# A node pass whose centring and bias addition move from VectorE to TensorE and PSUM

## The diff under test

TensorE forms the centred rows in PSUM: the identity times `nx`, plus a matrix of -1/48 on the diagonal times the row sums, spread over the features. It also forms the second-layer rows plus bias in PSUM: the identity times the bias rows, plus the identity times the rows in `wt`. VectorE and ScalarE read the two results there; `nd` is gone, the squares get a pair of buffers for each of the two sums, and the row sums get two buffers. VectorE now works on three chunks in turn. The eight PSUM banks become slices of one tensor.

```diff
+                    nc.vector.tensor_scalar(minus_mean[:, :], ident[:, :], -1.0 / F, None, ALU.mult)
...
+            HR = ROWS // 2
+            ps1, ps2 = ([banks[0:HP, 4 * k + 2 * b:4 * k + 2 * b + 2, 0:HR * F] for b in range(2)] for k in range(2))
...
                     def body(i, s, end=None):
                         part(load, i, s, 0, end)
+                        part(lambda *at: root(*at, s_v1, s_s1, nu1, ns1, c2[0:HP, :]), i, s, 4, end)
+                        part(lambda *at: root(*at, s_v3, s_s3, nu3, ns3, 1.0 / F), i, s, 5, end)
+                        part(lambda *at: root(*at, s_v2, s_s2, nv2, ns2, 1.0, eps_keep), i, s, 4, end)
+                        part(lambda *at: root(*at, s_v4, s_s4, nv4, ns4, 1.0 / F), i, s, 5, end)
+                        part(lambda *at: square(*at, s_c1, s_q1, nq1, ps1), i, s, 3, end)
                         part(keep_x, i, s, 3, end)
...
                         part(ends_of, i, s, 3, end)
-                        part(lambda *at: square(*at, s_c2, s_q2), i, s, 3, end)
+                        part(lambda *at: square(*at, s_c2, s_q2, nq2, ps2), i, s, 4, end)
...
+                @block.tensor
+                def _(pe):
+                    def center(i, s):
+                        n, b = i * U + s, s % 2
+                        pe.wait_ge(s_nx[s], 32 * i + 32)
+                        wait(pe, s_x2, n - 1)
+                        pe.sem_inc(pe_turn, 1)
+                        for h in range(2):
+                            nc.tensor.matmul(in_rows(ps1[b])[:, h, :, :], ident[0:HP, 0:HP], nx[s][:, h * HR:(h + 1) * HR, :], start=True, stop=False)
+                        pe.wait_ge(s_nm, n + 1)
+                        pe.sem_inc(pe_turn, 1)
+                        for h in range(2):
+                            last = nc.tensor.matmul(in_rows(ps1[b])[:, h, :, :], minus_mean[0:HP, 0:HP], mid(nm[b][:, h * HR:(h + 1) * HR], HR), start=False, stop=True)
+                        last.then_inc(s_c1, 1)
+
+                    def add_bias(i, s):
+                        n, b = i * U + s, s % 2
+                        wait(pe, s_o, n - 1)
+                        pe.sem_inc(pe_turn, 1)
+                        for h in range(2):
+                            nc.tensor.matmul(in_rows(ps2[b])[:, h, :, :], ident[0:HP, 0:HP], bias2c[0:HP, :].unsqueeze(1).to_broadcast([HP, HR, F]), start=True, stop=False)
+                        pe.wait_ge(s_x2, n + 1)
+                        pe.sem_inc(pe_turn, 1)
+                        for h in range(2):
+                            last = nc.tensor.matmul(in_rows(ps2[b])[:, h, :, :], ident[0:HP, 0:HP], wt[s][:, h * HR:(h + 1) * HR, F:2 * F], start=False, stop=True)
+                        last.then_inc(s_c2, 1)
...
-                    def center(i, s):
+                    def total(i, s):
                         n, b = i * U + s, s % 2
                         dve.wait_ge(s_nx[s], 32 * i + 32)
-                        ch[1].turn(n)
-                        ch[1].then(nc.vector.tensor_reduce(nm[:, :], nx[s][:, :, :], AX.X, ALU.add))
-                        nc.vector.scalar_tensor_tensor(out=nd[b][:, :, :], in0=mid(nm[:, :], ROWS), scalar=-1.0 / F, in1=nx[s][:, :, :], op0=ALU.mult, op1=ALU.add).then_inc(s_c1, 1)
+                        wait(dve, s_c1, n - 1)
+                        nc.vector.tensor_reduce(nm[b][:, :], nx[s][:, :, :], AX.X, ALU.add).then_inc(s_nm, 1)
...
-                        nc.vector.tensor_tensor(wt[s][:, :, 2 * F:3 * F], nd[b][:, :, :], mid(nr3[:, :], ROWS), ALU.mult).then_inc(s_x3, 1)
+                        nc.vector.tensor_tensor(split(wt[s][:, :, 2 * F:3 * F]), in_rows(ps2[b]), spread(nr3[:, :]), ALU.mult).then_inc(s_x3, 1)
...
-                        nc.vector.tensor_tensor(no[b][:, :, :], nd[b][:, :, :], mid(nr4[:, :], ROWS), ALU.mult).then_inc(s_o, 1)
+                        nc.vector.tensor_tensor(split(no[b]), in_rows(ps2[b]), spread(nr4[:, :]), ALU.mult).then_inc(s_o, 1)
...
-                        ch[4].then(nc.vector.tensor_tensor(wt[s][:, :, F:2 * F], nd[b][:, :, :], mid(nr2[:, :], ROWS), ALU.mult))
-                        nc.vector.tensor_tensor(nd[b][:, :, :], wt[s][:, :, F:2 * F], bias2c[0:HP, :].unsqueeze(1).to_broadcast([HP, ROWS, F]), ALU.add).then_inc(s_c2, 1)
+                        nc.vector.tensor_tensor(split(wt[s][:, :, F:2 * F]), in_rows(ps1[b]), spread(nr2[:, :]), ALU.mult).then_inc(s_x2, 1)
 
                     def body(i, s, end=None):
-                        part(center, i, s, 0, end)
-                        part(sum3, i, s, 1, end)
-                        part(sum1, i, s, 0, end)
-                        part(third, i, s, 1, end)
-                        part(second, i, s, 0, end)
-                        part(fourth_of, i, s, 1, end)
-                        part(second_rows, i, s, 0, end)
-
-                    drained(dve, body, 1, turns_n)
+                        part(total, i, s, 0, end)
+                        part(sum1, i, s, 1, end)
+                        part(sum3, i, s, 2, end)
+                        part(second, i, s, 1, end)
+                        part(third, i, s, 2, end)
+                        part(second_rows, i, s, 1, end)
+                        part(fourth_of, i, s, 2, end)
+
+                    drained(dve, body, 2, turns_n)
```

More of the change, by code:

```diff
@@ L176, in gnn @@
         lneps = sb("lneps", [P, 1])
+        minus_mean = sb("minus_mean", [P, P])
         eps100 = sb("eps100", [P, 1])
@@ L212, in gnn @@
         cr = slots("cr", [P, T, 3], n=2)
-        bank = [ctx.enter_context(nc.psum_tensor(f"bank{b}", [P, GE], F32)) for b in range(8)]
+        banks = ctx.enter_context(nc.psum_tensor("bank", [P, 8, GE], F32))
+        bank = [banks[:, b, :] for b in range(8)]
         def wide(ps, w, n=T):
@@ L652, in gnn, with split, in_rows, spread @@
             nx = [sc(f"nx{s}", [HP, ROWS, F]) for s in range(U)]
-            no, nd, nq = ([sc(f"{n}{b}", [HP, ROWS, F]) for b in range(2)] for n in ("no", "nd", "nq"))
-            nm, ns1, ns2, ns3, ns4, nr1, nr2, nr3, nr4, nu1, nu2, nv2, nu3, nu4, nv4 = (
-                sc(n, [HP, ROWS]) for n in ("nm", "ns1", "ns2", "ns3", "ns4", "nr1", "nr2", "nr3", "nr4", "nu1", "nu2", "nv2",
+            no, nq1, nq2 = ([sc(f"{n}{b}", [HP, ROWS, F]) for b in range(2)] for n in ("no", "nq1", "nq2"))
+            nm = [sc(f"nm{b}", [HP, ROWS]) for b in range(2)]
+            HR = ROWS // 2
+            ps1, ps2 = ([banks[0:HP, 4 * k + 2 * b:4 * k + 2 * b + 2, 0:HR * F] for b in range(2)] for k in range(2))
+            def split(ap):
+                return ap.rearrange("p (h r) f -> p h r f", h=2)
+            def in_rows(ps):
+                return ps.rearrange("p h (r f) -> p h r f", f=F)
+            def spread(ap):
+                return ap.rearrange("p (h r) -> p h r", h=2).unsqueeze(3).to_broadcast([HP, 2, HR, F])
+            ns1, ns2, ns3, ns4, nr1, nr2, nr3, nr4, nu1, nu2, nv2, nu3, nu4, nv4 = (
+                sc(n, [HP, ROWS]) for n in ("ns1", "ns2", "ns3", "ns4", "nr1", "nr2", "nr3", "nr4", "nu1", "nu2", "nv2",
                                             "nu3", "nu4", "nv4"))
@@ L658, in gnn @@
             s_ow = [scope.sem(f"n_ow{b}") for b in range(2)]
-            (s_c1, s_c2, s_q1, s_q2, s_v1, s_v2, s_v3, s_v4, s_s1, s_s2, s_s3, s_s4, s_x3, s_o, s_pc, s_xc, s_a1, s_a3, s_a4, s_a6, s_a7) = (
-                scope.sem(f"n_{n}") for n in ("c1", "c2", "q1", "q2", "v1", "v2", "v3", "v4", "s1", "s2", "s3", "s4", "x3", "o",
-                                              "pc", "xc", "a1", "a3", "a4", "a6", "a7"))
+            (s_nm, s_x2, s_c1, s_c2, s_q1, s_q2, s_v1, s_v2, s_v3, s_v4, s_s1, s_s2, s_s3, s_s4, s_x3, s_o, s_pc, s_xc, s_a3, s_a4, s_a6, s_a7) = (
+                scope.sem(f"n_{n}") for n in ("nm", "x2", "c1", "c2", "q1", "q2", "v1", "v2", "v3", "v4", "s1", "s2", "s3", "s4", "x3", "o",
+                                              "pc", "xc", "a3", "a4", "a6", "a7"))
             turns_n = CHUNKS // U
@@ L690, in _, with square @@
                 def _(act):
-                    def square(i, s, s_in, s_done):
+                    def square(i, s, s_in, s_done, nq, ps):
                         b = s % 2
                         act.wait_ge(s_in, i * U + s + 1)
-                        nc.scalar.activation(nq[b][:, :, :], nd[b][:, :, :], ACT.Square).then_inc(s_done, 1)
+                        nc.scalar.activation(split(nq[b]), in_rows(ps[b]), ACT.Square).then_inc(s_done, 1)
                     def root(i, s, s_in, s_done, of, to, scale, eps=lneps):
@@ L716, in body @@
                         part(load, i, s, 0, end)
-                        part(keep_x, i, s, 3, end)
[L718 to L722, removed]
+                        part(lambda *at: root(*at, s_v1, s_s1, nu1, ns1, c2[0:HP, :]), i, s, 4, end)
[3 more added lines that the diff above has]
+                        part(lambda *at: square(*at, s_c1, s_q1, nq1, ps1), i, s, 3, end)
+                        part(keep_x, i, s, 3, end)
```

(23 more changed lines are left out.)

## What the kernel has to compute

```python
def _layernorm(x, axis=-1, eps=1e-05):
    m = jnp.mean(x, axis=axis, keepdims=True)
    v = jnp.var(x, axis=axis, keepdims=True)
    return (x - m) / jnp.sqrt(v + eps)
...
x = _layernorm(x + _L0_gnn_ref(x, edge_attr_48, src, dst, L0_gnn_eps), axis=-1)
x = _layernorm(x + _L1_gnn_ref(x, edge_weight, src, dst), axis=-1)
x = _layernorm(x + _L2_gnn_ref(x, edge_weight1, L2_gnn_weight1, L2_gnn_weight2, L2_gnn_bias1, L2_gnn_bias2, src, dst, edge_type_8), axis=-1)
x = _layernorm(x + _L3_gnn_ref(x, L3_gnn_theta_w, L3_gnn_theta_b, L3_gnn_phi_w, L3_gnn_phi_b, src, dst), axis=-1)
```

## The kernel as it stood

| what | value |
|---|---|
| time, median of 3 runs (lowest to highest) | 4204.06 us (4191.04 to 4214.55) |
| the profiled execution: time, span | 4199.09 us, 4197.3 us |
| PE busy | 2460.5 us (59%) |
| DVE busy | 2828.0 us (67%) |
| ACT busy | 1334.0 us (32%) |
| POOL busy | 2753.1 us (66%) |
| mean DMA traffic | 140 GB/s |

### Its profile

The page is one execution under the profiler, slowest core; times in us unless marked ns, Lnnn a source line. Parts: engine busy times, 40 slices in busy tenths (PEclk is TensorE's granted clock), DMA queues, the critical chain, the costliest instruction groups (busy, mean ns, idle before and its releaser), DMA issues. The chain is left out here.

```text
span 4197.3 us, 58139 instructions
## 1 busy us (share of the span) xinstructions
PE 2460.5 (59%) x9282; PEld 1231.1 (29%) x9282; DVE 2828.0 (67%) x7308; ACT 1334.0 (32%) x4703; POOL 2753.1 (66%) x2688
## 2 busy tenths in 40 slices
PE   3730000477775997478564588888873008976554
PEld 2520000233332454222111244444441003333332
DVE  7989999799996787479432477778864225653333
ACT  0023333355553454222110244444431113431111
POOL 4747774577774777577475366667766766647776
PEclk9975555799998999689786698989985559995555
DMA  6947777788886654366322665556642553332111
GB/s 215 405 147 213 220 216 198 188 203 204 203 205 157 186 157 134 90 155 164 79 65 51 136 143 131 136 137 143 142 105 41 156 133 70 73 61 38 37 37 25
DMA packets 513323, 587.90 MB, mean 140 GB/s; under 512 B 222598, under 2 KB 402382, under 8 KB 508182
## 3 DMA queue, kind: packets, MB, share of 16 engines
q1 hardware_dynamic: 365050, 417.75, 33.2%
q0 software_dynamic: 92160, 94.65, 16.3%
q10 hardware_dynamic: 55972, 74.03, 5.7%
HBM read 289.08 MB, written 303.60 MB: 141 GB/s over the span
## 5 line engine op out<-in xcount | busy, mean ns | idle before, releaser
L508 POOL DMA_INDIRECT xdst<-in_x,dstc x400 | 456.6, 1142 | 232.8 <-issue 191.4
L284 POOL DMA_INDIRECT gb<-nodes,ib x400 | 388.1, 970 | 226.5 <-issue 117.9
L268 PE MATMUL bank<-ident,act 128*99 128x128 f32 x400 | 67.3, 293 | 639.0 <-ACT act L910 630.4
L1265 POOL DMA_INDIRECT out<-e_xob,e_ob x256 | 263.8, 1030 | 78.0 <-issue 76.4
L304 PE MATMUL bank<-chosen,rec 128*6 128x512 bf16 x1200 | 301.7, 405 | 0.6 <-ACT packed L901 0.6
L284 POOL DMA_INDIRECT cgb<-layer,ib x160 | 175.5, 1097 | 116.4 <-ACT ib L2397 69.9
L284 POOL DMA_INDIRECT ugb<-nodes,ib x160 | 161.7, 1011 | 133.1 <-issue 80.4
L297 PE MATMUL bank<-l_chosen,l_rec 128*3 128x512 f32 x480 | 244.0, 657 | 0.2 <-DVE l_chosen L291 0.2
L278 PE MATMUL bank<-ident,scan 99*128 99x99 f32 (+2 forms) x1120 | 199.1, 303 | 74.7 <-DVE scan L2165 35.8
L268 PEld LDWEIGHTS bank<-ident,act 128*99 128x99 f32 x400 | 49.2, 172 | 650.8 <-issue 650.8
L278 PEld LDWEIGHTS bank<-ident,scan 99*128 99x128 f32 (+2 forms) x1120 | 156.7, 212 | 253.7 <-issue 253.7
(11 more groups left out here) (332 smaller groups left out, 7210.6 us busy)
## 6 DMA issues: line engine op xcount, KB each, us to landing
nodes<-wt SPq DMA_DIRECT2D x40, 1286.2 KB
lone_rows<-gb ACTq DMA_DIRECT2D x100, 294.0 KB
parents<-zeros SPq DMA_DIRECT2D x21, 960.0 KB, 24.1
upper_rows<-tb SPq DMA_DIRECT2D x100, 194.0 KB, 4.4
deep_sum<-zeros SPq DMA_DIRECT2D x20, 960.0 KB, 21.7
layer<-zeros SPq DMA_DIRECT2D x20, 960.0 KB, 25.1
kb<-edge_keep SPq DMA_DIRECT2D x100, 192.0 KB
e_lsb<-lone_rows SPq DMA_DIRECT2D x64, 294.0 KB
```

Of the source, the lines that this page charges most:

```text
L268: last = nc.tensor.transpose(slot(dst_ps[0:w, :], t), rows_sb[:, t, c0:c0 + w], ident[:, :])
L284: yield nc.gpsimd.indirect_dma_start(out=dst[s][:, t, 0:width], out_offset=None, in_=table, in_offset=bass.IndirectOffsetOnAxis(ap=ib[s][: ...
L508: nc.gpsimd.indirect_dma_start(out=xdst[:, k * F:(k + 1) * F], out_offset=None, in_=a["x"], in_offset=bass.IndirectOffsetOnAxis(ap=dstc[:, ...
L1265: nc.gpsimd.indirect_dma_start(out=out, out_offset=bass.IndirectOffsetOnAxis(ap=ob[s][:, t:t + 1], axis=0), in_=xo[s][:, t, :], in_offset= ...
```

## Measured

The kernel now needs 2.0% less time.

The kernel takes 4119.9 us (median of 8 runs, 4117.8 to 4133.0) against 4205.3 us (8 runs, 4191.0 to 4214.6): a ratio of 0.9804, interval 0.9787 to 0.9820, about 85 us less.

The account below looks back on a forecast made before the run. The prediction took VectorE to bound the node pass: 92 us less, minus about 12 us for PSUM and drain, gives 80 us, less 4 us for other possible caps. Forecast 4128 us, range 4096 to 4170; faster 0.87, same 0.08, slower 0.05.

Parts of the forecast that it names:

- VectorE set the node pass: Node pass, about 271 to 757 us: VectorE, busy 448.1 of 486 us, sets each chunk's 12.1 us.
- VectorE's period becomes about 9.8 us: Node pass: centring and bias addition leave VectorE, 2.32 of 12.1 us for each chunk; 40 x 2.3 = 92 us less.
- few new waits: VectorE's order: two wide reductions stand between what TensorE or ScalarE must deliver and its use.
- Reading PSUM: Three wide VectorE operations now read PSUM, a few hundredths of a microsecond more each.
- The deeper drain: Node pass: the pipeline drains one chunk deeper; counted with PSUM reading in about 12 us of lost gain.
- the 12 us taken off for these two: Loss for PSUM reading and the deeper drain, taking the node pass's gain from 92 to 80 us.
- the 4 us taken off for transfers, GpSimd and TensorE together: Node pass: 4 us off the 80 us gain for three others that could cap VectorE's period.
- the term that failed: TensorE in the node pass: eight 480-column matmuls at half clock, about 8.0 us for each chunk, under 9.8.
- The way to slower that the prediction named: TensorE at half clock, weight loads not overlapping, Square and reductions waiting: 13.1 us for each chunk, about 4245 us; slower 0.05.
- GpSimd was expected to speed up: Node pass: 272 fetches, 426 us with gaps, would end about 20 us after VectorE unless faster beside fewer two-SBUF-operand operations.
- The transfers: Node pass: DMA, share 0.73 before, keeps time in hand; among what the 4 us were taken off for.

## Review

### Why the prediction was right

The main cause is as forecast: VectorE set the node pass, and two wide operations of 1.16 us in each of 40 chunks were taken off it. VectorE's busy time in the pass fell by 92.3 us, from 448.1 to 355.8 us, its idle time rose by 6.3 us, from 37.9 to 44.2 us, and the kernel went from 4205.3 to 4119.9 us (forecast 4128). With VectorE doing both operations again, in the new three-chunk order, the kernel took 4188.4 us; with either of them back, 4142.7 and 4145.7 us.

A chunk's period, below, is the time from its row sums on VectorE to the next chunk's; a pass is one matmul instruction in the trace.

- The forecast was "VectorE's period becomes about 9.8 us": right in size. The median is 9.57 us, and the mean from 303.9 us to the last chunk at 645.2 us is 9.75 us (341.2 us over 35 periods).
- The order was forecast to bring few new waits. In sum that came out: VectorE's waits before its two sums of squares were 14.6 us before and are 18.4 us now. But this is two effects that the forecast did not count, and that they nearly cancel is luck: the new order alone took those waits away altogether and made the kernel 12 us faster, and the way over TensorE brought 18.4 us back, 14.3 us of it before the sum of the second squares.
- Reading PSUM was to cost VectorE a few hundredths of a microsecond for each operation; no run shows such a cost (1159 ns for the second-layer rows from PSUM, 1160 ns from SBUF). The deeper drain cost little: from the last chunk's row sums to the last output's store it is now 25.9 us (645.17 to 671.03) and was 17.9 us (738.84 to 756.72), 8 us more, but the first two chunks start 7.3 us closer together than before (1.9 instead of 9.2 us). So the 12 us taken off for these two were too much. Nor does any run show the 4 us taken off for transfers, GpSimd and TensorE together; in place of these 16 us the runs show the 6.3 us of added idle time.
- TensorE was the term that failed. The prediction took one matmul for one record of 1071 ns at half clock, "about 8.0 us for each chunk, under 9.8". But the matmul that it took the price from shows as two records already in the kernel before, here one in order of time (start, duration, engine):

```profile
3807.12 1.94 PE L2669 MATMUL bank<-xT,pm 48*48 48x512 f32 x2
```

In the changed kernel, too, a float32 matmul of 480 columns is two passes, spaced about 0.40 us at a granted clock of 1 and 0.80 us at half: sixteen for each chunk, 6.4 us at full clock and 12.8 us at half, which wouldn't have fitted into a period of 9.8 us. It fits because the granted clock was 0.91 in the pass, which the prediction had not claimed; that part was luck. And the price was not throughput but one chain: from the second-layer rows that VectorE writes, over TensorE's four passes that add them to the bias and ScalarE's Square, to VectorE's next sum. Where those four passes took 3.28 to 3.53 us, about what they take at half clock, the mean period was 10.30 us; where they took 1.85 us, 9.49 us. Leaving half of TensorE's matmuls out made the kernel slower (4146.4 us, clock 0.69, mean period 10.30 us); forming the bias product twice made the clock 0.97, those passes short in all of the last 35 chunks and the mean period 9.45 us (4108.7 us).
- The way to slower that the prediction named, TensorE at half clock and the Square waited for, exists: TensorE's same work in the old two-chunk order took 4357.6 us, VectorE waiting 256 us for the Squares in a median period of 16.05 us. What kept the change out of it was the deeper order, which puts two reductions and the end of another chunk ahead of the sum that waits.
- GpSimd was expected to speed up, and did: 1198 to 944 ns for each fetch. The last is issued at 615.5 us, well before the pass ends. With the centring alone moved, the mean was 1174 ns and the last fetch was issued at 683.4 us, later than the changed kernel's pass ends (671 us); that such fetches would have held the changed kernel up is argued from this, not run.
- The transfers did not bind: with the bias product formed twice the pass was shorter still, at a DMA share of 0.88 instead of 0.85.

### What to carry to other kernels

Work moved off the engine that sets the pace can come back as a chain over the engines it went to. Think of giving the order one chunk more of depth with the move, and judge the two together: here the deeper order alone was worth 12 us, and the move without it made the kernel 157 us slower than before. Price a float32 matmul by the time from one instruction to the next and by how many instructions one call becomes, at both clocks. Where a short chain over TensorE is waited for, look at the duration of those very passes chunk by chunk; less work on TensorE isn't always better (here half of its matmuls left out cost some 26 us).

### What the runs showed of the hardware

- TensorE's granted clock (1 is 2.4 GHz, 0.5 is 1.2 GHz) in the node pass was 0.50 with no matmuls, 0.69 and 0.70 in the kernels with 8 passes (matmul instructions) for each chunk, 0.91 with 16 in the changed kernel and 0.97 with 20; but 0.75 with 16 in the old two-chunk order, where TensorE waits some 6.75 us in each chunk for VectorE. The four passes that add the second-layer rows took 1.85 us at full clock and about 3.5 us at half.
- A fetch by GpSimd took 944 to 946 ns in every kernel in which no wide VectorE operation has two SBUF operands (the changed one, its work in the old order, half of TensorE's matmuls left out, the bias product twice), 1005 ns with two such operations for each chunk (the bias alone moved), 1174 ns with three (the centring alone moved), and 1154 and 1198 ns with five (the new order alone, and the kernel before). So their number isn't all that counts. In the trace of the kernel before, a fetch that starts in the centring's 1.16 us takes 1.90 us, one beside a reduction 0.94 us:

```profile
497.44 1.15 DVE L742 TENSOR_REDUCE nm<-nx 125x20 f32<-125x960 f32 x1
...
497.45 0.94 POOL L508 DMA_INDIRECT xdst<-in_x,dstc  x1 [0.30 <-issue]
...
498.62 1.16 DVE L743 SCALAR_TENSOR_TENSOR nd<-nm,nx 125x960 f32<-125x960 f32 x1
...
498.69 1.90 POOL L508 DMA_INDIRECT xdst<-in_x,dstc  x1 [0.30 <-issue]
```

The Trainium skill's page "SBUF — State Buffer", section "Who interferes with whom", says that a VectorE instruction with two SBUF inputs contends with a GpSimd instruction that reads SBUF. The trace agrees for these fetches, 1.90 against 0.94 us, and shows that a PSUM operand in place of one of the two ends it: a mean of 944 ns in the changed kernel.
- VectorE's float32 operations took the same time from PSUM as from SBUF, 1159 and 1160 ns for 960 elements in each of 125 partitions. The Trainium skill's page "VectorE: DVE Perf Modes", section "Why PSUM operands drop a tier", has float32 at the basic rate with a PSUM operand; the trace agrees, and shows the same time with both operands in SBUF.
